# Loading the first input group as two strided halves in an audio tower kernel

## The diff under test

Group 0's x comes in two transfers, first the even positions and then the odd ones, each 256 KB in pieces of 512 B (four for each partition). The even half has a semaphore of its own, on which the calls on even positions wait; the sum waits for both halves. Group 1's x stays one transfer.

```diff
+        x_even = ctx.enter_context(nc.semaphore("x_even"))
...
             sp.dma_start(first[:], weights["first"]).then_inc(first_loaded, 16)
-            sp.dma_start(Q[0].xT, x[0]).then_inc(x_loaded[0], 16)
+            sp.dma_start(Q[0].xT[:, :, 0, :], x[0][:, :, 0, :]).then_inc(x_even, 16)
+            sp.dma_start(Q[0].xT[:, :, 1, :], x[0][:, :, 1, :]).then_inc(x_loaded[0], 16)
             sp.dma_start(Q[1].xT, x[1]).then_inc(x_loaded[1], 16)
...
-                    pe.wait_ge(*((S[q]["x_summed"], nth(q, "x_summed")) if part == 0 else (x_loaded[q], 16)))
+                    pe.wait_ge(*((S[q]["x_summed"], nth(q, "x_summed")) if part == 0 else (x_even, 16) if q == 0 and part == 2 else (x_loaded[q], 16)))
...
             def sum_x(q):
+                if q == 0:
+                    dve.wait_ge(x_even, 16)
                 dve.wait_ge(x_loaded[q], 16)
```

## The program it belongs to

```python
def _L0_tok_ref(user_batch, filt, W_k, b_k):
    n_win = L - F                                   # 256 - 8 = 248 windows
    windows = user_batch[:, idx, :]                 # 8 consecutive positions each
    W = W_k.reshape(F, D, -1)                       # 8 taps, 128 -> 64
    out = jnp.einsum('blfd,fd,fdk->blk', windows, filt, W)
    return jax.nn.relu(out + b_k)
...
h = _L0_tok_ref(x, L0_tok_filt, L0_tok_W_k, L0_tok_b_k)
h = h + _L0_attn_ref(_layernorm(h, axis=-1), ...)
h = h + _L0_ffn_ref(_layernorm(h, axis=-1), ...)
```

## Baseline

| | |
|---|---|
| time, median of 3 runs | 138.57 us (137.99 to 138.64) |
| the profiled execution | 139.07 us, span of its slowest core (core 0) 137.3 us |
| spans of the eight cores | 135.1 to 137.3 us |
| granted TensorE clock, mean of a core | 0.995 to 1.000 |
| TensorE busy (core 0) | 118.4 us, 86% of the span |
| VectorE / ScalarE / GpSimd busy | 73.6 / 67.1 / 39.1 us |
| x: issue to landing, median of the two | 6.6 us for 512 KB |
| first `sum_x` begins | 7.04 us on core 0, 5.60 us on core 7, the others between |

### Profiler output for the unedited kernel

One profiled execution on the slowest core, in us unless ns is written; L12 is line 12 of the kernel. 1 busy time (PEld: TensorE's weight loads), 2 busy tenths in 40 slices (PEclk: granted clock), 3 DMA queues, 4 the chain that ended last, 5 costly groups with the idle time before them and its releaser, 6 DMA issues.

```text
span 137.3 us, 6087 instructions; the slowest of 8 cores (135.1 to 137.3 us)
## 1 busy us (share of the span) xinstructions
PE 118.4 (86%) x2774; PEld 81.0 (59%) x2774; DVE 73.6 (54%) x155; ACT 67.1 (49%) x128; POOL 39.1 (28%) x68
## 2 busy tenths in 40 slices
PE   0099998999999899899998798878989999999990
PEld 0066764444366667688887576753655357975780
DVE  0350123769998888752513564585655763343252
ACT  4100345597983677344345342348556765633700
POOL 8103012327435230000000403102258100599430
PEclk9999999999999999999999999999999999999998
DMA  3970000500013000000000000000000000000004
GB/s 90 210 257 1 0 5 0 155 15 5 0 24 138 2 10 5 0 5 5 5 5 5 5 0 5 5 5 0 0 5 5 0 0 5 5 2 5 5 5 153
DMA packets 1178, 3.94 MB, mean 29 GB/s; under 512 B 128, under 2 KB 128, under 8 KB 1152
## 3 DMA queue, kind: packets, MB, share of 16 engines
q1 hardware_dynamic: 1152, 3.55, 9.1%
HBM read 3.02 MB, written 0.52 MB: 26 GB/s over the span
## 4 chain that ended last, share of the span: by engine, by line
PE 74%; DVE 9%; ACT 7%; DMA 4%; issue 2%; POOL 1%; SPq 0%; DVEq 0%; ACTq 0%
PE psum L746 11%; PE psum L428 10%; PE psum L733 10%; PE psum L385 8%; PE psum L593 4%; DMA late<-in_x 4%; PE psum L609 3%; PE psum L460 3%; PE psum L556 2%; PE psum L437 2%; PE psum L774 2%; PE psum L760 1%; PE psum L669 1%; PE psum L470 1%; PE psum L656 1%
## 5 line engine op out<-in xcount | busy, mean ns | idle before, releaser
L330 POOL TENSOR_TENSOR st<-st,minus_half 128x8 f32<-128x8 f32 x6 | 10.3, 1712 | 55.8 <-DVE st L1241 55.8
L347 POOL TENSOR_TENSOR kT<-kT,early 128x512 f32<-128x512 f32 x12 | 15.1, 1273 | 18.3 <-DVE early L1421 18.1
L1099 ACT ACTIVATE early<-psum,rest 128x512 f32<-128x512 f32 x24 | 15.3, 690 | 3.8 <-PE psum L733 3.8
L733 PE MATMUL psum<-staged_hats,w_up 64*64 64x512 f32 x128 | 16.8, 605 | 0.1
L746 PEld LDWEIGHTS psum<-rest,early 128*64 128x64 f32 x384 | 12.2, 138 | 5.9 <-issue 4.2
L1421 DVE TENSOR_TENSOR early<-psum,conv_sum_gate 128x512 f32<-128x512 f32 x14 | 9.7, 690 | 11.0 <-PE psum L746 9.2
L746 PE MATMUL psum<-rest,early 128*64 128x64 f32 x384 | 13.5, 224 | 0.3 <-DVE kT L1421 0.2
L428 PE MATMUL psum<-late,w_step 128*64 128x248 f32 x32 | 5.6, 498 | 7.2 <-DMA late<-in_x 7.2
L1335 DVE TENSOR_TENSOR gate_rows<-psum,rest 128x512 f32<-128x512 f32 x10 | 6.9, 690 | 3.6 <-PE psum L593 3.6
L428 PEld LDWEIGHTS psum<-late,w_step 128*64 128x64 f32 x32 | 3.2, 179 | 8.5 <-issue 7.1
L1074 ACT COPY aT_XT<-psum 128x512 f32<-128x512 f32 x8 | 4.7, 587 | 6.8 <-PE psum L385 6.8
(11 more groups left out here) (210 smaller groups left out, 271.2 us busy)
## 6 DMA issues: line engine op xcount, KB each, us to landing
late<-in_x SPq DMA_DIRECT2D x2, 512.0 KB, 6.6
front<-in_front SPq DMA_DIRECT2D x1, 577.5 KB, 8.8
rest<-in_rest SPq DMA_DIRECT2D x1, 568.0 KB, 3.7
w_up<-in_up SPq DMA_DIRECT2D x1, 512.0 KB, 3.5
out<-sq_y SPq DMA_DIRECT2D x2, 256.0 KB, 2.2
first<-in_first SPq DMA_DIRECT2D x1, 268.0 KB, 3.5
```

The lines of the kernel that those rows point to most:

```text
L330: nc.gpsimd.tensor_tensor(Q[q].st[:, 1, :], Q[q].st[:, 0, :], minus_half[:], ALU.pow).then_inc(S[q]["norm_rstd"], 1)
L347: nc.gpsimd.tensor_tensor(t.acc[:], t.acc[:], t.product[:, e % 2, :], ALU.add).then_inc(S[q]["added"], 1)
L733: last = mm(bank(q, k)[dup[b], :], w_up[dup[a], e, b * HALF:(b + 1) * HALF], Q[q].xnT[dup[a], :], start=True, stop=True)
L1099: activation(Q[q].hid[e % HID_SLOTS][a], bank(q, UP_BANKS[n % len(UP_BANKS)]), ACT.Gelu, bias=b_up[:, e:e + 1]).then_inc(S[q]["act_done"], 1)
```

## Forecast, written ahead of the run

The prediction took the landing of group 0's first usable x to set when TensorE's convolutions begin. From 138.57 us it took off 0.3 us for the earlier even half, giving 138.3 us, range 137.2 to 139.4 us.

## Timing with the edit

Run time went down by 0.71%.

| | before | after |
|---|---|---|
| median of 20 runs each | 139.20 us | 138.12 us |
| ratio after/before | | 0.9929, 95% interval 0.9911 to 0.9946 |
| spans of the cores in the profiled execution, mean | 136.12 us | 135.40 us |
| spans, lowest to highest | 135.1 to 137.3 us | 134.3 to 137.0 us |

The change makes the kernel faster by 0.7%, which is 0.0071 x 139.2 = 0.99 us. The ratio leaves out one slow run of the kernel before (152.11 us). The median of 138.12 us lies inside the stated range; the gain is three times the forecast 0.3 us. The forecast started from 138.57 us, the median of three runs; over 20 runs the kernel before took 139.20 us.

What follows compares the result with a forecast made beforehand.

Steps and rivals of the forecast that it cites:

- TensorE starts when x lands, and a shift of the start reaches the end nearly one for one: Kernel start: TensorE runs nothing until group 0's x lands, 5.84 us of transfer; a shift reaches the end nearly fully.
- The slow stretch: First sixteen matmuls on TensorE: 3.58 us against 1.85 us for sixteen later ones; an earlier start runs through it earlier.
- Pieces of 512 B move at little better than half the rate of 4 KB pieces, so the even half lands only 0.3 us sooner: Group 0's x load: eight times as many packets, at little better than half rate; even half about 0.3 us sooner.
- The odd half some 2 us behind the even one: Group 0's second x transfer: the odd half follows the even one by some 2 us, landing near 8.8 us.
- the sum of 0.69 us: Group 0's sum over x, after the odd half's landing near 8.8 us: 0.69 us, put at 9.6 us together.
- 256 KB are worth 1.0 us at 245 to 304 GB/s: First ten calls need 256 KB, not 512 KB: worth about 1.0 us if 512 B packets move as fast as 4 KB.
- The price of small pieces: Group 0's x in 512 B packets: at a third of the rate or less, start slips about 1 us, time 139.6 us.
- The delay of the odd half is hidden behind the calls on even positions: Group 0's convolution: odd half and sum done at 9.6 us, while even calls occupy TensorE until about 11 us.
- Group 1's later x is hidden: Group 1's x load: its later landing has more room still, since its convolution starts only after w_diff's.
- The cores' landings differ by more than the gain and the slowest core counts, so no change is the likeliest single outcome: Across the cores, at the landing of x: chance 0.42 of a time within 0.5%, against 0.34 faster and 0.24 slower.

## Review

### Why the prediction was right on the direction and short on the size

The main cause of the measured gain is the early wait: with the change the ratio is 0.9929, and with the same two transfers but a wait for both halves it is 1.0092. The gain is the difference of two larger terms, and both show in the runs:

| group 0's x | calls on even positions wait for | ratio to the kernel before |
|---|---|---|
| one transfer, pieces of 512 B | all of it | 1.0097 (1.0065 to 1.0128) |
| two transfers, pieces of 512 B | both halves | 1.0092 (1.0048 to 1.0136) |
| two transfers, pieces of 512 B (the change) | the even half | 0.9929 (0.9911 to 0.9946) |
| two transfers, pieces of 2 KB | both halves | 1.0030 (1.0004 to 1.0056) |
| two transfers, pieces of 2 KB | the even half | 0.9879 (0.9844 to 0.9913) |

With the wait for both halves put back, the split costs 0.0092 x 139.24 = 1.28 us (0.7 to 1.9 us by its interval). Letting the first ten calls go on the even half alone gives back 0.0092 + 0.0071 = 0.0163, or 2.27 us. The difference is the gain of 0.99 us.

That the median of 138.12 us came within 0.2 us of the forecast 138.3 us is partly luck: the gain was 0.7 us larger than forecast, and the kernel before measured 0.63 us more over 20 runs than in the three runs from which the forecast was taken.

Point by point:

- **TensorE starts when x lands, and a shift of the start reaches the end nearly one for one: right.** The first matmul moved by -0.84 us as a mean of the cores, the addition that completes group 0's convolution by -0.64 us, the span by -0.72 us. The 0.20 us between the first two is the wait of core 5 for the odd half, told below: without that core they moved by -0.80 and -0.79 us. The slow stretch moved along with the start: on core 0 the first sixteen matmuls took 3.58 us in both kernels. In all five kernels of the table the stretch from that addition to the end of the span kept its length (121.4 to 121.8 us as a mean of the cores, 121.76 us before).
- **Pieces of 512 B move at little better than half the rate of 4 KB pieces, so the even half lands only 0.3 us sooner: this step failed.** The first matmul came 0.84 us sooner as a mean of the cores, and the kernel gained 0.99 us. The rate was an estimate that no run had shown, and the traces do not bear it out. As a mean of the cores the DMA engines moved 278 GB/s from 3 to 4 us with the change and 275 before; from 4 to 7 us it was 149 against 218 GB/s, two thirds, and with one transfer of 512 B pieces 236 GB/s. Nor were the packets slower themselves: for the same 1.91 MB in the first 14 us, their time was 51.6% of the 16 engines' time before and 50.1% with the change. With the change the loss shows between the packets and in the last pieces, which land late.
- **The odd half some 2 us behind the even one: about right; its delay against the whole x came out smaller, 1.28 us where the sum has 1.8.** The prediction put the odd half of core 0 at 8.8 us, 1.8 us behind the 7.02 us of the whole x and some 2.1 us behind the even half. By the times, that delay is 1.28 us and the lead of the even half 2.27 us. The two differences, about 0.5 and 0.2 us, add up to the missing 0.7 us, but with the intervals above only their sum is sure. (8.8 us and the sum of 0.69 us make 9.5 us, not 9.6; nothing hangs on it.)
- **256 KB are worth 1.0 us at 245 to 304 GB/s: not a rate of x.** These figures were read from windows after the landing. In the windows before it, on core 0 of the kernel before, the engines moved less (GB/s in the last column):

```profile
3.00:4.00 1.00, 0.00 (x0) 0.00 (x0) 0.00 (x0) 0.00 (x0) 0.78 (x10) 1.00 0.73 200
4.00:5.00 1.00, 0.00 (x0) 0.00 (x0) 0.69 (x1) 0.22 (x1) 0.00 (x0) 1.00 1.38 143
5.00:6.00 1.00, 0.00 (x0) 0.00 (x0) 0.36 (x1) 0.26 (x1) 0.00 (x0) 1.00 0.58 172
6.00:7.00 1.00, 0.00 (x0) 0.00 (x0) 0.00 (x0) 0.00 (x0) 0.00 (x0) 1.00 1.11 279
```

  Together these four microseconds carry 794 KB, more than the 512 KB of group 0's x: the end of the weights ahead of it or the start of group 1's x is among them. So no window gives the rate of one transfer, and the landing has to be read itself.

- **The price of small pieces was real.** One transfer of the same bytes in 512 B pieces, with no other change to waits, costs 0.97%, or 0.0097 x 139.14 = 1.35 us. The Trainium skill, page "DMA: Bandwidth & Descriptors", section "Specifications", gives 512 B as the smallest transfer for line rate. By the packets' own time this case agrees (51.8% of the engines' first 14 us with that one transfer, 51.6% before); the kernel was slower all the same, and for its time the measurement decides. Whether it is the size of the pieces or the gap of 512 B between them in memory was not separated.
- **The delay of the odd half is hidden behind the calls on even positions: right on seven cores of eight.** The sum began 1.71 us later as a mean, and only core 5 waited for it, 1.03 us. There the even calls had started at 5.27 us and the sum at 9.49 us. The forecast had a start near 7 us and the odd half at 8.8 us; the earlier start and the later odd half both used up the slack.
- **Group 1's later x is hidden: right.** Its sum came 1.18 us later, at 10.22 us, and no matmul of group 1 waited for it.
- **The cores' landings differ by more than the gain and the slowest core counts, so no change is the likeliest single outcome: this did not hold.** Over the timed runs the slowest core's span was 136.4 us as a mean with the change and 137.4 us in the two series of the kernel before that list spans: the slowest core won 1.0 us, the mean core 0.7 to 0.9 us.

What stays open: the landing of the same transfers differed between two executions by 0.4 to 0.5 us as a mean of eight cores (8.16 and 7.72 us with 512 B pieces, 7.17 and 6.67 us with 2 KB), so a landing of one trace is good to about half a microsecond, and the verdicts rest on the ratios. For the same reason the share of the second transfer (0.3% with 2 KB pieces, none seen with 512 B) is not settled. One transfer in 512 B pieces moved the first matmul by 0.57 us as a mean of the cores in its one trace, from 6.56 to 7.13 us; by the times it cost 1.35 us. Over the timed runs the mean core lost 0.85 us there and the slowest 1.47 us; why the slowest loses more is not shown.

### What to carry to other kernels

When an engine idles on a first load, price the split of that load as two terms: the lead of the first part over the last, and what the new pieces cost the whole. Here they were 2.3 us and 1.3 us, by the times of the kernel with and without the early wait. Lay the data out so that each part is one piece on a partition: with 2 KB pieces the ratio was 0.9879 (0.9844 to 0.9913) where 512 B pieces gave 0.9929 (0.9911 to 0.9946), for no more than another order in memory. The Trainium skill, page "Perfetto Trace Analysis", section "DMA Optimizations", names both effects, that a split may let some work start sooner and that small transfers carry overhead. These runs show the first as the 2.3 us, and a price of small pieces of 1.35 us. Price a transfer by its own landing, not by the GB/s of a window, which carries its neighbours' bytes too. Look for the next limit behind the load: on three cores of eight it was already the weights.

### What the runs showed of the hardware that was not expected

The packets of 512 B did not take longer per byte. The DMA queue of core 0 in the first 14 us, the kernel before and then the changed one (packets, MB, the time of the packets as a share of the 16 engines' time):

```profile
q1 hardware_dynamic: 576, 1.91, 53.7%
q1 hardware_dynamic: 1488, 1.91, 47.1%
```

As a mean of the cores the share is 51.6% before, 50.1% with the change and 51.8% with one transfer of 512 B pieces. In the packet records of the traces, a piece of 512 B took 33 ns as a mean in the changed kernel and a piece of 4 KB of x 267 ns before, eight times as long for eight times the bytes.

In the changed kernel the cost shows as time between packets and as late last pieces. From 4 to 7 us the DMA share of its windows is 0.72 as a mean of the cores, where it was 0.96. Half of group 0's pieces had moved by 4.1 us and the last by 7.7 us; with two transfers in pieces of 2 KB and the same early wait it was 4.2 and 6.7 us (means of the cores). When the last piece of 512 B had moved, 67 of the 128 packets of group 1's x had moved already. All the first loads together ended at 10.38 us before, 11.25 us with the change and 10.69 us with one transfer of 512 B pieces. What holds the last pieces back is not shown.

The windows alone mislead here. As a mean of the eight cores, between 4 and 6 us, the engines moved 135.6 GB/s in the changed kernel and 201.5 GB/s in the kernel before, but 246.5 GB/s with one transfer of 512 B pieces, which still cost 0.97%. The landing and the ratio told the price.
